# Quarter-array masks, three small PSUM banks, range-cleared semaphores and ScalarE modulation in a four-layer transformer kernel

## What was changed

- a0: every score matmul is issued as two with 64 stationary columns each (quarters of the array) instead of one with 128. The mask matmuls are quarters as well, and only the two 64x64 diagonal blocks of a 128x128 tile are masked by them; the block that is masked whole gets its value from one more feature row of the packed queries and keys (1 on one side, `BIG` on the other) inside the score product. An increment of a semaphore that nobody waits for (`quartered`) stands on TensorE before each group of quarters.
- a3: `to_act` has one double bank instead of two, `misc` three single banks instead of one; waits on bank ends that one `misc` bank implied are written out.
- f0: sigmoid on ScalarE and two VectorE products become one Silu on ScalarE and one VectorE product.
- a2 and f3: the modulation of the normalized rows (128x256, out of PSUM) moves from VectorE to ScalarE: twice a batch in a2, once in f3.
- Semaphores are cleared by ranges of numbers, one instruction for each unbroken range.
- The written-out orders of a0, a3, a2, f0, f1 and f3 are other permutations of their steps. In f1 the `in` matmuls stand one turn earlier.

```diff
             def _(pool):
-                for sem in self.sems:
-                    pool.sem_clear(sem)
+                for numbers in runs(sorted(sem.num for sem in self.sems)):
+                    pool.sem_clear(numbers)
+
+
+def runs(numbers):
+
+    ends = [n for n, k in enumerate(numbers) if n + 1 == len(numbers) or numbers[n + 1] != k + 1]
+    return [range(numbers[first], numbers[last] + 1) for first, last in zip([0] + [n + 1 for n in ends], ends)]
 
...
-        self.to_act = Ring(s, "to_act", 2, width=2)
-        self.misc = Ring(s, "misc", 1)
+        self.to_act = Ring(s, "to_act", 2 if a.kind == "causal" else 1, width=2)
+        self.misc = Ring(s, "misc", 1 if a.kind == "causal" else 3)
         self.outs = s.bank("outs")
...
+        self.quartered = s.sem("quartered")
...
             if kind == "hT":
                 pe.wait_ge(self.xhat_ready, b + 1)
                 bank = misc.fill(pe)
+                hT_written = misc.empty()
...
             elif kind == "q":
+                pe.wait_ge(self.misc.free, hT_written)
                 bank = misc.fill(pe)
...
 
     def pe_masks(self, pe, bank, which, units, at):
 
-        for n, cols in enumerate((slice(0, P), slice(P // 2, P)) if which == 0 else (slice(0, P // 2), slice(0, P))):
+        for n in range(2):
+            cols = slice(64 * n, 64 * n + 64)
             for half in range(2):
                 r = slice(64 * half, 64 * half + 64)
-                out = bank[:, half * 512:(half + 1) * 512].rearrange("p (u k) -> p u k", u=units)[:, :, at + cols.start:at + cols.stop]
-                mm = pe.matmul(out, self.res["half_ident"][r, n, :],
-                               self.res["half_masks"][r, 2 * which + n:2 * which + n + 1, cols].broadcast_to([64, units, cols.stop - cols.start]),
+                out = bank[cols, half * 512:(half + 1) * 512].rearrange("p (u k) -> p u k", u=units)[:, :, at + cols.start:at + cols.stop]
+                mm = pe.matmul(out, self.res["half_ident"][r, n, cols],
...
                                start=False, stop=True, skip_group_check=True)
         return mm
+
+    def side(self, pe):
+
+        if self.a.kind != "causal":
+            return P
+        pe.sem_inc(self.quartered, 1)
+        return P // 2
 
...
             pe.wait_ge(self.qT_ready, b + 1)
...
+        w, side = nk * P, self.side(pe)
         for u in range(units):
             for half in range(2):
                 r = slice(64 * half, 64 * half + 64)
                 c = half * 512 + u * w
-                mm = pe.matmul(bank[:, c:c + w], self.qT[slot][r, row + u, qt * P:(qt + 1) * P],
-                               self.kT[slot][r, (row + u) // a.sets, 0:w], start=(u == 0), stop=True, skip_group_check=True)
+                for q in range(0, P, side):
+                    mm = pe.matmul(bank[q:q + side, c:c + w], self.qT[slot][r, row + u, qt * P + q:qt * P + q + side],
+                                   self.kT[slot][r, (row + u) // a.sets, 0:w], start=(u == 0), stop=True, skip_group_check=True)
         if a.kind == "causal":
             mm = self.pe_masks(pe, bank, 0, units, qt * P)
         to_dve.filled(mm)
...
         bank = to_act.fill(pe)
+        side = self.side(pe)
         queries, keys = slice(qt * P, (qt + 1) * P), slice(kb * P, (kb + 1) * P)
         spans = [(c, 0, 4)] if a.sets > 1 else [(4 * c + u, u, 1) for u in range(4)]
         for head, u, units in spans:
             for half in range(2):
                 r = slice(64 * half, 64 * half + 64)
-                out = bank[:, half * 512 + u * P:half * 512 + (u + units) * P].rearrange("p (u q) -> p u q", u=units)
-                mm = pe.matmul(out, self.kT[slot][r, head, keys], self.qT[slot][r, 4 * c + u:4 * c + u + units, queries],
-                               start=(u == 0), stop=True, skip_group_check=True)
+                for n in range(0, P, side):
+                    out = bank[n:n + side, half * 512 + u * P:half * 512 + (u + units) * P].rearrange("p (u q) -> p u q", u=units)
+                    mm = pe.matmul(out, self.kT[slot][r, head, keys.start + n:keys.start + n + side],
+                                   self.qT[slot][r, 4 * c + u:4 * c + u + units, queries],
+                                   start=(u == 0), stop=True, skip_group_check=True)
         if a.kind == "causal" and kb == qt:
...
         for t in range(QT):
-            pool.memset(self.packed_q[t][:, :, :, :], 0.0)
+            ins = pool.memset(self.packed_q[t][:, :, :, :], 0.0)
+        ins.then_inc(self.blank, 1)
         for v in self.v:
             pool.memset(v[:, :, :, self.a.hd:self.a.hd + 1], 1.0)
             ins = pool.memset(v[:, :, :, self.a.hd + 1:32], 0.0)
+        if self.a.kind == "causal":
+            pool.wait_ge(self.blank, 1)
+            for t in range(QT):
+                ins = pool.memset(self.packed_q[t][0:64, :, 6, 3 + t], 1.0)
         ins.then_inc(self.cleared, 1)
 
...
         for t in range(QT):
             ins = dve.memset(self.packed_k[t][:, :, 6, 0:3], -1.0)
+            if a.kind == "causal":
+                ins = dve.memset(self.packed_k[t][64:P, :, 6, 3 + t], BIG)
         ins.then_inc(self.started, 1)
         dve.wait_ge(self.started, 2)
...
+                self.past(act, self.proj.full, turn, k, 1)
+                fronts.emptied(self.nc.scalar.activation(self.hT[:, :], bank[:, 0:TOK], ACT.Identity,
+                                                         bias=mod[:, 0, bass.ds(b, 1)], scale=mod[:, 1, bass.ds(b, 1)]))
+            elif kind == "v_copy":
+                fronts.bank()
             elif kind == "modulate_next":
-                nexts.bank()
+                bank = nexts.take(act)
+                nexts.emptied(self.nc.scalar.activation(self.next_hT[:, :], bank[:, 0:TOK], ACT.Identity,
+                                                        bias=mod[:, 2, bass.ds(b, 1)], scale=mod[:, 3, bass.ds(b, 1)]))
...
                 nexts.emptied(self.nc.scalar.copy(self.res["y"][:, bass.ds(b * QT, QT), :].rearrange("p t d -> p (t d)"), bank[:, 0:TOK]))
-        for share in (proj, nexts, turned, scores):
+        for share in (fronts, proj, nexts, turned, scores):
             share.end()
...
                                                     bias=self.b_up[:, e, c:c + 1])
                 ups.emptied(ins)
-            elif kind == "sigmoid":
+            elif kind == "lit":
                 e, = at
                 act.wait_ge(self.gates.free, shorted[e])
-                self.nc.scalar.activation(self.sig[e % self.DEEP][:, :, :], self.short[e % self.DEEP][:, :, :], ACT.Sigmoid,
-                                          bias=self.sig_bias[:, 0:1], scale=-self.ALPHA).then_inc(self.sig_ready, 1)
+                self.deep(act, self.hidden_ready, turn, k, e)
+                self.nc.scalar.activation(self.lit[e % self.DEEP][:, :, :], self.short[e % self.DEEP][:, :, :], ACT.Silu,
+                                          bias=self.lit_bias[:, 0:1], scale=-self.ALPHA).then_inc(self.lit_ready, 1)
         gates.end()
...
-                dve.wait_ge(self.sig_ready, self.nth(turn, k, e))
-                dve.tensor_tensor(self.lit[e % DEEP][:, :, :], self.sig[e % DEEP][:, :, :], self.raised[e % DEEP][:, :, :],
-                                  ALU.mult).then_inc(self.lit_ready, 1)
-            elif kind == "hidden":
-                e, = at
                 dve.wait_ge(self.lit_ready, self.nth(turn, k, e))
                 self.deep(dve, self.downs.full, turn, k, e)
-
-                dve.scalar_tensor_tensor(out=self.hidden[e % DEEP][:, :, :], in0=self.short[e % DEEP][:, :, :], scalar=self.LIMIT,
-                                         in1=self.lit[e % DEEP][:, :, :], op0=ALU.subtract, op1=ALU.mult).then_inc(self.hidden_ready, 1)
+                dve.tensor_tensor(self.hidden[e % DEEP][:, :, :], self.lit[e % DEEP][:, :, :], self.raised[e % DEEP][:, :, :],
+                                  ALU.mult).then_inc(self.hidden_ready, 1)
             elif kind == "combine":
                 e, = at
                 if e:
```

More of the change, by code:

```diff
@@ L556 @@
+        (1, "scoresT", 0), (0, "odds"), (0, "places"), (1, "scoresT", 1), (0, "weight")],
     "a2": [
[L557 to L560, removed]
@@ new lines @@
+        (1, "scores", 0), (0, "norm"), (1, "size", 0), (1, "scores", 1), (1, "max", 0), (0, "xhat"), (1, "size", 1),
+        (0, "hT"), (2, "out"), (1, "exp", 0), (1, "max", 1), (0, "modulate"), (0, "v"), (1, "exp", 1), (1, "turn"),
+        (0, "qk"), (1, "probsT"), (1, "mix"), (3, "next_norm"), (2, "finish"), (3, "next_xhat"), (3, "next_hT"),
+        (0, "v_copy"), (1, "mixed"), (0, "qk_copy"), (3, "modulate_next"), (3, "by_token"), (1, "mixedT"), (3, "y"),
+        (1, "mixedT_copy")],
+    "f0": [
+        (1, "into", 0), (1, "up", 0), (0, "norm"), (1, "into", 1), (1, "gate", 0), (1, "clamp", 0), (0, "xhat"),
+        (1, "up", 1), (1, "gate", 1), (1, "lit", 0), (1, "into", 2), (1, "lit", 1), (2, "down", 6),
```

(95 more changed lines are left out.)

80 lines of the change are left out of this document (27 added, 53 removed).

## The program it belongs to

```python
for each layer:
    sa, ca, ga, sb, cb, gb = split(silu(c) @ wmod)        # per batch, 128 wide
    x = x + ga * attention(layernorm(x) * (1 + ca) + sa)
    x = x + gb * ffn(layernorm(x) * (1 + cb) + sb)
# attention 0: causal, 64 query heads of width 8 over 16 key heads (stage a0)
# ffn 0: 2 of 8 experts, clipped swiglu, 256 hidden (stage f0)
#   g = min(gate, 7); u = clip(up, -7, 7); h = g * sigmoid(1.702 * g) * (u + 1)
# attention 1: 16 heads of 64, ghost softmax (a1); ffn 1: FP4-quantized gated MLP (f1)
# attention 2: one head of 128, causal, softmax of |scores| (a2)
# ffn 2: two layers of windowed attention (w) and gated MLP (g)
# attention 3: 16 heads of width 8, full (a3); ffn 3: 4 of 16 small experts (f3)
```

## The kernel as it stood

| What | us |
|---|---|
| median of 3 runs (lowest, highest) | 4095.95 (4093.57, 4104.13) |
| the profiled execution: its own time, its span | 4106.04, 4104.2 |
| PE busy over the span | 3413.5 |
| DVE busy | 3046.9 |
| ACT busy | 2149.4 |

### One profiled run, no edit

The page is one execution under the profiler, slowest core; times in us unless marked ns, Lnnn a source line. Parts: engine busy times, 40 slices in busy tenths (PEclk is TensorE's granted clock), DMA queues, the critical chain, the costliest instruction groups (busy, mean ns, idle before and its releaser), DMA issues. The chain is left out here.

```text
span 4104.2 us, 89655 instructions
## 1 busy us (share of the span) xinstructions
PE 3413.5 (83%) x35845; PEld 2394.4 (58%) x35845; DVE 3046.9 (74%) x7163; ACT 2149.4 (52%) x4384; POOL 380.8 (9%) x340
## 2 busy tenths in 40 slices
PE   5899999999899989999984556899779987677776
PEld 3555555555688857777762344566556665444444
DVE  4777777777599956666657867788568886688867
ACT  2566666666677735454443333677337772244431
POOL 1000000000000000000000001333123320100000
PEclk8999999999999979999996778999989999788889
DMA  3000000000100010000000000000000000000000
GB/s 105 3 4 4 4 3 4 4 4 4 38 1 1 1 37 2 1 2 1 2 2 15 1 24 5 12 1 2 14 6 2 1 2 4 17 3 3 3 2 21
DMA packets 30889, 37.25 MB, mean 9 GB/s; under 512 B 14457, under 2 KB 24721, under 8 KB 29201
## 3 DMA queue, kind: packets, MB, share of 16 engines
q1 hardware_dynamic: 30480, 31.55, 2.5%
HBM read 27.39 MB, written 2.18 MB: 7 GB/s over the span
## 5 line engine op out<-in xcount | busy, mean ns | idle before, releaser
L1025 DVE TENSOR_REDUCE a_row_max<-a_to_dve_bank 128x4 f32<-128x1024 f32 (+1 forms) x512 | 625.4, 1221 | 145.5 <-PE a_to_dve_bank L814 130.7
L916 ACT ACTIVATE res_arena<-a_to_act_bank 128x1024 f32<-128x1024 f32 x384 | 384.7, 1024 | 228.5 <-PE a_to_act_bank L814 112.0
L832 PE MATMUL a_to_dve_bank<-a_kT,a_qT 64*128 64x256 bf16 (+1 forms) x2560 | 213.5, 264 | 66.9 <-DVE a_row_max L1025 61.7
L3163 ACT ACTIVATE w_probs<-w_scores_bank,w_shift,w_inverse 128x128 f32<-128x128 f32 x512 | 191.4, 481 | 131.8 <-DVE w_shift L3274 131.8
L870 PE MATMUL a_outs<-res_arena,a_v 128*32 128x128 f32 x6144 | 247.5, 287 | 1.2 <-ACT a_featured L925 0.9
L1665 ACT ACTIVATE a_probs<-a_scores_bank,a_shift 128x256 f32<-128x256 f32 (+1 forms) x512 | 211.8, 458 | 69.3 <-DVE a_shift L1722 69.3
L1675 ACT COPY a_probsT<-a_turned_bank 128x512 f32<-128x512 f32 x192 | 117.3, 611 | 245.3 <-PE a_turned_bank L1589 245.2
L3191 POOL TENSOR_TENSOR w_inverse<-w_total,w_power 128x16 f32<-128x16 f32 x64 | 184.5, 2901 | 442.4 <-DVE w_total L3237 442.3
L851 PE MATMUL a_to_act_bank<-a_qT,a_kT 64*128 64x128 bf16 (+1 forms) x1792 | 202.4, 303 | 4.5 <-DMA a_qT<-a_maxT 3.7
L870 PEld LDWEIGHTS a_outs<-res_arena,a_v 128*32 128x32 f32 x6144 | 153.5, 112 | 80.9 <-issue 54.6
L907 ACT COPY a_qT<-a_to_act_bank 128x2048 bf16<-128x2048 bf16 (+1 forms) x96 | 151.7, 1581 | 70.1 <-PE a_to_act_bank L762 70.0
(11 more groups left out here) (399 smaller groups left out, 8636.8 us busy)
## 6 DMA issues: line engine op xcount, KB each, us to landing
res_gate<-gates SPq DMA_DIRECT2D x8, 1024.0 KB, 7.3
a_qT<-a_maxT SPq DMA_DIRECT2D x192, 8.0 KB
a_qT<-a_maxT SPq DMA_DIRECT2D x192, 2.0 KB
res_arena<-in_L_gate_up SPq DMA_DIRECT2D x1, 2048.0 KB
res_arena<-mod_rows SPq DMA_DIRECT2D x1, 2048.0 KB, 9.5
out<-res_x SPq DMA_DIRECT2D x1, 2048.0 KB, 8.7
cst_wmod<-in_L_wmod SPq DMA_DIRECT2D x4, 384.0 KB, 4.5
res_arena<-in_L_w SPq DMA_DIRECT2D x1, 1536.0 KB, 6.9
```

Of the source, the lines that this page charges most:

```text
L832: mm = pe.matmul(bank[:, c:c + w], self.qT[slot][r, row + u, qt * P:(qt + 1) * P], self.kT[slot][r, (row + u) // a.sets, 0:w], start=(u == ...
L916: to_act.emptied(self.nc.scalar.activation(self.probs[exps % 4][:, :, :].rearrange("p a q -> p (a q)"), bank[:, :], ACT.Exp, scale=self.a. ...
L1025: to_dve.emptied(dve.tensor_reduce(self.row_max[:, qt, :, row:row + units], bank[:, :].rearrange("p (a u k) -> p a u k", a=2, u=units), AX ...
L3163: ins = self.nc.scalar.activation(self.probs[t][:, c, g, :], scored[:, at_bank:at_bank + P], ACT.Exp, bias=self.shift[:, t, c, g:g + 1], s ...
```

## Timing with the edit

Change in run time: -3.4%.

| | before | after |
|---|---|---|
| median, us (lowest to highest) | 4099.27 (4093.57 to 4104.13, 4 runs) | 3957.99 (3955.56 to 3961.82, 4 runs) |
| profiled span, us | 4104.2 | 3958.1 |
| PE, DVE, ACT busy, us | 3413.5, 3046.9, 2149.4 | 3307.9, 2928.8, 2205.0 |

The ratio is 0.9656, 95% interval 0.9642 to 0.9671: 141 us less. The times of before include those measured beside it. The two profiled executions, from which the stages are read, differ by 146 us.

What follows compares the result with a forecast made beforehand. The prediction took a0, the main target, as held by TensorE (923 us busy of 1044), with VectorE becoming co-limiter. Gains of 95 + 20 + 5 + 16 + 4 + 15 = 155 us gave 3941 us, range 3865 to 4030.

Steps and rivals of the forecast that it cites:

- Four quarters run at once: a0: if four quarters overlap as two halves do, masks cost about 0.15 and 0.12 us, 5.5 us a batch.
- The rival: a0: quarters on different columns do not overlap, score groups double from 0.23 to 0.46 us, kernel 4130 us; slower given 0.06.
- The 25 us set down for issuing more and narrower matmuls: a0: issue of many narrow split score matmuls may return about 25 us of the 140 us saved, leaving some 115.
- What the masks cost: a0: four masks take 0.40 us behind an `exp`, 0.29 behind a two-unit `max`; 228 us in 16 batches, 140 go.
- Of the 115 I count 95: a0: of some 115 us of TensorE work that remain saved, 95 us are counted as time gained.
- co-limiter: a0: VectorE, with 1.22 us for each maximum and one double bank, becomes the co-limiter; the refill it waits for shortens too.
- a3: 20 forecast: a3, both engines near 80% busy of 350 us: more small banks free VectorE, one `to_act` bank binds ScalarE; 20 us gained.
- f0: 5 forecast: f0: bound by TensorE (365 of 377 us), so Silu, which frees VectorE, gives 5 us.
- f1: 4 forecast: f1: gives 4 us; the prediction names no mechanism.
- a2: 10 forecast: a2: 0.54 us of VectorE work goes twice a batch, 17 us, of which 10 are counted.
- f3: 6 forecast: f3: 0.54 us of VectorE work goes once a batch, 9 us, of which 6 are counted.
- Clears: 15 forecast: Stage ends: range clears take 1.2 us off each of some 12, 15 us, estimated from a0's 3.4 us end gap.

## Looking back

### Why the prediction was right in its sum and wrong in its main step

The sum was 3941 us, the measured time 3957.99, inside the range of 3865 to 4030 us, and the direction was right. Its largest step was not. Part of the agreement is luck: a0 gave less than forecast, while a3, a2, f1 gave more and f0 and f3 less, and these errors cancel in part.

**The main cause.** a0, the causal attention of 64 small heads, went from 1042.6 to 963.6 us, 79 of the 146 us between the two profiled executions (141 by the medians). Two parts did it in equal shares: matmuls issued as quarters of the array with narrower masks, and the new written-out order. With half-array score and mask matmuls put back alone a0 took 997.1 us, with the old order put back alone 997.0, and the kernel 3993.4 and 3997.3 us against 3958.0. Quarter masks behind half-array scores gave nothing in the whole (3993.2 us): a switch between the two shapes cost TensorE 0.09 us each time.

**Four quarters run at once: right.** The forecast took it from two halves that overlap. Four quartered score matmuls of 512 columns took 0.24 us, as two halves did (0.22 to 0.23), and sixteen of 128 columns 0.22. The rival, by which quarters on different columns would not overlap and the kernel would take 4130 us, fell. The 25 us set down for issuing more and narrower matmuls show only as 0.02 us more for a group behind an `exp`, some 8 us in 16 batches by an estimate from that.

**What the masks cost: too high.** The forecast priced four masks of before at 0.40 us and, behind a two-unit maximum, 0.29, read at one place, and took 140 us of TensorE work off. By the medians over 248 to 600 us the two-unit masks took 0.16 us before (0.26 with another tile shape behind them) and take 0.06 (0.18) as quarters; those of an `exp` took 0.33 (0.42) and take 0.11 (0.21 to 0.23). With 0.21 us saved for each of 24 wide groups a batch and 0.09 for each of 16 two-unit ones, that is 104 us by estimate. The place that the forecast read had a granted clock of 0.58 in the microsecond from 511. In the whole, TensorE's busy time in a0 fell by 88 us where 115 were forecast.

**How much TensorE time becomes time: the step that failed.** "Of the 115 I count 95" gave the whole gain of a0 to the masks and none to the order, with 0.83 us of time for each us of TensorE work. Against halves under the same new order, 79 us less of TensorE's busy time gave 33.5 us: 0.42. Under the old order 95 us (922.6 to 827.9) gave 43: 0.46. The forecast named VectorE as the co-limiter and still priced the stage by TensorE. With each row maximum read over half of its keys, VectorE's work fell by 192 us and a0 by 84.3, or 0.44 us for each; leaving out all masks that are left took 54 us off TensorE and 28.7 off a0, or 0.53. Neither engine alone holds a0. The order, which was given nothing in a0, was worth 33.4 us under quarters and 43 under halves. So the total for a0 came near (95 forecast, 76.7 measured without the clears at its end) by luck, for a reason that is half of the real one.

**What the order did.** The largest difference that was found in TensorE's waits is the one before it transposes the row maxima of a batch's first 128 tokens: 26.1 us in all before the change, 26.6 with the old order put back, 4.8 in the changed kernel. The new order puts four steps between VectorE's splitting of the maxima and that transpose, where the old one has one. That this gives most of the order's gain is argued from these waits; the step was not moved alone.

**What the clock did.** After such a wait of 1.76 us, at 264.6 us, the granted clock of the kernel before fell: it stands at 0.70 in the microsecond from 265 and at 0.50 (1.2 GHz) in the two after it, and is back at 1.00 from 269. This comes back in most batches. From 120 to 960 us the clock stands at 0.95 to 0.97 in 11 of 14 stretches of 60 us, and with the new order and halves at 0.99 or 1.00 in all of them. TensorE was then busy 914.1 us in a0 instead of 922.6 for the same matmuls. So the worth of the order under halves holds some clock as well, and how much of the 43 us was not separated.

The head of a0 is another matter. There the changed kernel stands at 0.50 from 25 to 85 us, where the one with halves put back stands at 1.00, 1.00 and 0.87. That this does not come of the quarters, and is cheap, is shown by the kernel whose only other change is a3's old PSUM rings, with the same a0. Each line has the stretch, its length, the busy us (and instructions) of PE, PEld, DVE, ACT and POOL, the granted clock, the DMA share and GB/s. First the changed kernel:

```profile
25.00:45.00 20.00, 6.63 (x30) 3.77 (x30) 8.28 (x21) 3.45 (x3) 9.44 (x12) 0.50 0.74 264
45.00:65.00 20.00, 12.09 (x128) 8.75 (x132) 8.14 (x17) 8.78 (x6) 1.86 (x2) 0.50 0.00 1
65.00:85.00 20.00, 12.31 (x162) 7.03 (x158) 13.82 (x22) 2.48 (x2) 1.15 (x1) 0.50 0.00 1
```

and with a3's old rings:

```profile
25.00:45.00 20.00, 4.50 (x12) 1.89 (x13) 9.46 (x24) 2.48 (x2) 11.25 (x12) 1.00 0.79 268
45.00:65.00 20.00, 13.25 (x141) 10.07 (x138) 7.19 (x17) 9.74 (x6) 1.86 (x2) 0.95 0.00 1
65.00:85.00 20.00, 10.88 (x150) 5.55 (x146) 13.48 (x20) 2.48 (x2) 1.15 (x1) 0.50 0.00 1
```

So with the same code the clock at the head differs from run to run. With this much more of it a0 took 959.9 us against 963.6. TensorE is busy only 31 and 29 us of these 60, so most of the head is waiting. By this pair of runs the lower clock there costs no more than some 4 us.

**The smaller stages.** a3: 20 forecast, 24.6 measured, by PSUM rings (one double bank for ScalarE, three small banks) and order together; with the old rings under the new order it took 509.3 us against 437.9 before and 413.3 after, so the gain cannot be read as that of the banks alone. f0: 5 forecast, 0.4 measured; VectorE's work there fell by 70 us and ScalarE's rose by 43, but TensorE stayed at 374 of 401 us, so the mechanism (TensorE sets it) was right and its size too large. The clears at its end gave 1.5 us, so Silu and the order together gave nothing. ScalarE's 43 us are not the Silu, which took 0.73 us where the sigmoid took 0.75. They are loads of its function table, 32 in place of one:

```profile
L2804 ACT ACT_TABLE_LOAD x16 | 20.5, 1283 | 13.8 <-DVE f_lowered L2876 13.6
L2827 ACT ACT_TABLE_LOAD x16 | 20.5, 1283 | 0.3
```

One stands before the Silu and one before another function of each batch. f1: 4 forecast, 11.7 measured, 2.4 of it by the clears; TensorE's wait for the quantized rows fell from 82.5 to 72.1 us under the new order. a2: 10 forecast, 15.8 measured, with 15 us off VectorE. f3: 6 forecast, 1.4 lost: VectorE's work fell by 7.5 us, but it fills only 100 of 143 us, and TensorE's weight loads wait 14.5 us for the modulated rows of ScalarE as they did 14.3 for those of VectorE. Clears: 15 forecast, right: VectorE's waits at the ten ends between stages fell from 28.5 to 14.2 us together.

**An error of reading.** The forecast took a3 as the stretch from 3560 to 3910 us; by the first VectorE instructions it runs from 3524.6 to 3962.5. It did not move the sum.

### What to carry to other kernels

When a cheaper instruction group saves time on one of two engines that hand a single bank to each other, do not price it at its whole: here 0.42 to 0.53 us came of each us saved on either engine. Test the other engine's share by shrinking its work. Price a group by the median of many places and not by one. Give all small matmuls of a burst one tile shape: narrow masks paid only once the scores before them were of their shape. A written-out order is a change of its own, in a0 worth as much as the one that it came with, and it belongs to its rings: with the rings of before, a3's new order took 71 us more than the old one. Before a function on ScalarE is exchanged for another, look for table loads in the trace.

### What the runs showed of the hardware

A switch from half-array to quarter-array matmuls cost 0.09 us in a0 (0.32 in place of 0.23 us from scores to masks), which made quarter masks behind half-array scores no faster in the whole (3993.2 against 3993.4 us). From half-array masks to the next work it took 0.09 to 0.10 us longer where that was of another tile shape (medians of 0.42 in place of 0.33, and 0.26 in place of 0.16). Sixteen matmuls with 64 stationary rows and columns and 128 moving columns each start within 0.22 us, as four of 128 stationary columns with 256 moving ones do in 0.23, and their issue did not show there. A maximum over 1024 float32 elements in PSUM took 1.22 us on VectorE, one over 512 took 0.69. A load of ScalarE's function table took 1.28 us; with Silu in place of sigmoid f0 had 32 of them where it had one. With semaphores cleared by ranges, VectorE's waits at ten stage ends fell by 14.3 us together.
